# A graph attention layer: Pool waits for ring slots once per four groups in place of once per group

## The diff under test

For n of 16 and more, only groups whose number is a multiple of four wait, and they wait for three counts more than before: for the slots of groups n to n + 3.

```diff
+RELEASE = 4
...
             def gather(n):
                 s = room_of(n % SLOTS)
...
-                if n >= SLOTS:
-                    pool.wait_ge(agg_ready, n - SLOTS + 1)
+                if n >= SLOTS and n % RELEASE == 0:
+                    pool.wait_ge(agg_ready, n - SLOTS + RELEASE)
                 for j in range(TILES if n < NG - 1 else LAST_TILES):
                     pool.indirect_dma_start(...).then_inc(kv_landed[s], 16)
```

## The computation

```python
Q = (x @ WQ).reshape(N, H, dh); K = (x @ WK).reshape(N, H, dh); V = (x @ WV).reshape(N, H, dh)
Eh = (edge_attr @ WE).reshape(-1, H, dh)
score = K[src] * Q[dst] / sqrt(dh) * Eh
score = exp(clip(score.sum(-1, keepdims=True), -5.0, 5.0))
wV = segment_sum(V[src] * score, dst);  Z = segment_sum(score, dst)
h = x + (wV / (Z + ATTN_EPS)).reshape(N, D)
gnn = (h - mean) * rsqrt(var + BN_EPS) * gamma + beta      # mean, var over the nodes
out = layernorm(x + gnn)                                   # over the 128 values of a node
```

## Where the time went without the edit

| | |
|---|---|
| time, median of 3 runs | 2190.44 us (2188.55 to 2192.96) |
| profiled execution: its own time, its span | 2190.8 us, 2188.9 us |
| PE busy | 1781.3 us (81%) |
| DVE busy | 1747.8 us (80%) |
| POOL busy | 1626.5 us (74%) |
| ACT busy | 806.9 us (37%) |
| mean granted TensorE clock | 0.752 of full speed |

### One profiled run, no edit

One profiled execution on the slowest core, in us unless ns is written; L12 is line 12 of the kernel. 1 busy time (PEld: TensorE's weight loads), 2 busy tenths in 40 slices (PEclk: granted clock), 3 DMA queues, 4 the chain that ended last, 5 costly groups with the idle time before them and its releaser, 6 DMA issues.

```text
span 2188.9 us, 41354 instructions
## 1 busy us (share of the span) xinstructions
PE 1781.3 (81%) x10834; PEld 1539.7 (70%) x10834; DVE 1747.8 (80%) x3730; ACT 806.9 (37%) x1872; POOL 1626.5 (74%) x1700
## 2 busy tenths in 40 slices
PE   8878789788777877877887887887888787788886
PEld 7767667667666766766776776776777676677675
DVE  6598878788787787888878888788787887878867
ACT  2443433333333343333333334334333333433316
POOL 7677777777777777777777777777777777777745
PEclk9986867777777686787777778678677777767768
DMA  9877666676766766676766676667676667667654
GB/s 358 294 225 211 205 197 200 213 200 198 213 203 188 211 205 202 199 210 193 208 201 202 197 214 199 202 199 214 192 206 203 202 196 217 200 185 209 197 186 118
DMA packets 250944, 452.45 MB, mean 207 GB/s; under 512 B 98126, under 2 KB 105758, under 8 KB 250144
## 3 DMA queue, kind: packets, MB, share of 16 engines
q1 hardware_dynamic: 171696, 235.83, 35.5%
q0 software_dynamic: 79088, 215.20, 33.7%
HBM read 420.87 MB, written 29.98 MB: 206 GB/s over the span
## 4 chain that ended last, share of the span: by engine, by line
PE 39%; DVE 37%; issue 14%; DVEq 5%; POOL 3%; DMA 1%; ACT 1%; SPq 0%; POOLq 0%; ACTq 0%
PE agg_ps L826 10%; PE aux_ps L838 8%; PE eh_ps L818 8%; DVE kq L1136 8%; DVE ssum L1139 7%; DVE kq L1130 6%; DVE ring L990 5%; PE agg_ps L828 4%; DVEq L1069 4%; PE qe_ps L809 3%; POOL ring L543 3%; DVE z_live L1089 2%; PE aux_ps L723 2%; DVE z_live L1093 2%; DVE onehot L1065 2%
## 5 line engine op out<-in xcount | busy, mean ns | idle before, releaser
L543 POOL DMA_INDIRECT ring<-kv_rows,src_t x1621 | 1545.4, 953 | 502.9 <-issue 480.3
L818 PE MATMUL eh_ps<-we_sb,ea 128*128 128x128 f32 x3328 | 626.0, 348 | 187.8 <-DVE kq L1136 187.0
L818 PEld LDWEIGHTS eh_ps<-we_sb,ea 128*128 128x128 f32 x3328 | 556.4, 253 | 205.4 <-issue 113.5
L826 PE MATMUL agg_ps<-onehot,ring 128*128 128x42 f32 x3328 | 537.5, 322 | 183.6 <-DVE ring L990 183.6
L826 PEld LDWEIGHTS agg_ps<-onehot,ring 128*128 128x128 f32 x3328 | 523.5, 239 | 223.3 <-issue 193.3
L621 ACT ACTIVATE qe_ps<-sclip 128x32 f32<-128x32 f32 x416 | 83.6, 201 | 1274.7 <-DVE sclip L1141 1251.4
L1130 DVE TENSOR_TENSOR kq<-ring,qe_ps 128x512 f32<-128x512 f32 x416 | 280.2, 673 | 241.8 <-PE qe_ps L809 167.1
L1136 DVE TENSOR_TENSOR kq<-kq,eh_ps 128x512 f32<-128x512 f32 x416 | 286.1, 688 | 51.1 <-PE eh_ps L818 7.2
L616 ACT ACTIVATE ohT<-ohT,ones 126x512 bf16<-126x512 bf16 x416 | 300.2, 722 | 13.5
L1139 DVE TENSOR_REDUCE ssum<-kq 128x32 f32<-128x512 f32 x416 | 285.4, 686 | 14.3
L614 ACT ACTIVATE ohT<-rel_wide,minus_w 126x512 bf16<-126x512 bf16 x416 | 294.9, 709 | 0.0
(11 more groups left out here) (146 smaller groups left out, 1022.2 us busy)
## 6 DMA issues: line engine op xcount, KB each, us to landing
ea<-in_edgeT SPq DMA_DIRECT2D x416, 256.0 KB
rel_wide<-rel_rows SPq DMA_DIRECT2D x208, 256.0 KB, 4.3
ring<-kv_rows,src_t POOLq DMA_INDIRECT x1621
q_win<-q_rows SPq DMA_DIRECT2D x416, 31.5 KB
kv_rows<-ring SPq DMA_DIRECT2D x24, 512.0 KB, 10.8
q_rows<-q_st SPq DMA_DIRECT2D x27, 360.0 KB, 3.1
ring<-in_xT SPq DMA_DIRECT2D x12, 512.0 KB, 8.5
xq<-in_xT SPq DMA_DIRECT2D x25, 240.0 KB
```

The costliest lines, as they stand in the source:

```text
L543: pool.indirect_dma_start(out=kv[:, s, j, :], out_offset=None, in_=kv_rows, in_offset=bass.IndirectOffsetOnAxis(ap=src_t[:, n * TILES + j: ...
L818: last = pe.matmul(eh_ps[s % 2][:, j * P:(j + 1) * P], ea[:, s % EARS, j * P:(j + 1) * P], we_sb[:, :], start=True, stop=True)
L826: pe.matmul(msg_ps[s % 2], kv[:, room_of(s), j, D:KV], onehot[:, s % 8, j, :], start=(j == 0), stop=(j == TILES - 1))
```

## Measured

About level: a run takes 0.36% more time than it did.

| | before | after |
|---|---|---|
| time, median | 2190.33 us (11 runs, 2185.5 to 2193.25) | 2197.96 us (10 runs, 2193.03 to 2199.97) |
| ratio after / before | | 1.0036, 95% interval 1.0026 to 1.0047 |
| span of the profiled execution | 2188.9 us | 2196.9 us |
| POOL busy | 1626.5 us | 1625.5 us |
| DVE busy | 1747.8 us | 1747.7 us |

What follows compares the result with a forecast made beforehand. The prediction saw the edge loop bound by a near tie between Pool's back-to-back gathers and PE and DVE. Nothing saved and a start stall shifting gathers 10.8 us gave 2190.4 + 10.8 = 2201 us, range 2195 to 2204; slower 0.90.

Steps and rivals of the forecast that it cites:

- The removed waits save nothing: Pool's edge loop: dropping 300 of 400 waits saves nothing, since first gathers behind a wait show the same 0.30 us idle.
- One stall at group 16 and none at group 20: Start of the edge loop: group 16's first gather starts at 112.6, 10.9 us late; group 20 brings no second stall.
- Pool has no slack to regain it: Pool after the stall: it never has slack to regain the delay, so all later gathers are some 10.8 us late.
- The shift reaches the end nearly whole: Last turn: DVE already waited for gathers and PE's z turn follows in the chain, so 2190.4 + 10.8 = 2201 us.
- The strongest way to the other side: Rival, not slower: last-turn slack plus 300 x 0.03 = 9 us saved, about 2191 us; same 0.07, faster 0.03.

## Afterwards

### Why the prediction was right, and which term was too large

The main cause of the 7.6 us is one stall of Pool at the start of the edge loop. Its first gather of group 16 now waits for four summed groups in place of one: it starts at 114.05 us in place of 101.73. The experiments ran on what is taken to be a second chip, where the kernel before took 2185.9 us. With single waits put back for groups 16 to 63 alone, and 264 of the 300 waits still left out, the kernel took 2184.4 us there. With the stall alone put into the kernel before, by letting group 16 wait for four summed groups, it took 2194.4 us, and with a stall until eight groups are summed 2209.2 us.

- **The removed waits save nothing: right.** The prediction read this from an idle time of 0.30 us in front of gathers with and without a wait. The rows that it names show 0.42 us in front of the first gather of group 16, where the wait was real, and 0.30 us only in front of the second. Over groups 16 to 415 of the same trace the reading holds: 0.306 us on the average in front of the first gather of a group, 0.305 us in front of the others. With 264 waits fewer and no stall the ratio was 0.9995 (0.9985 to 1.0005), and the mean distance of gathers was 1.2542 us, between the 1.2530 and the 1.2547 us of two kernels with all waits and a stall. A saving of up to 3.3 us lies within that interval.
- **One stall at group 16 and none at group 20: right, and its size nearly.** It was put at 10.9 us, from the fourth sum's end at 112.3. In the profiled execution of the changed kernel that end came at 113.8, mostly since the edge loop began 1.2 us later, and the start moved by 12.3 us. In the experiments the stall alone measured 9.6 us beyond the usual gap, and the changed kernel with ten gathers left out had 9.8 us at group 16. Its size hangs on how far Pool's first gathers are ahead of the first four groups, which differs between executions: in these three the first gather started at 71.1, 75.3 and 72.1 us, and the fourth sum ended at 113.8, 114.6 and 111.7 us.
- **Pool has no slack to regain it: right.** The 5.02 us per group that the prediction gives for Pool's pace are 5.03 us over the whole run, and nothing hangs on the difference. Behind the stall Pool sat idle for little but its 0.30 us between gathers (8 waits on PE share 15.6 - 13.2 = 2.4 us) over 2,000 us, and its last gather started 11.5 us later than before. The trace has Pool at 0.95 us busy per gather and the landing later still: the last gather of group 406 ended on Pool at 2069.83 us in the kernel before (2068.88 + 0.95), and DVE was released at 2073.72. That is as the Trainium skill describes it in Perfetto Trace Analysis, section What "DMA-bound" means: the slices on the issuing engine's track are the making of descriptors, not the movement of data. The trace agrees in that the landing comes later; what Pool does in its 0.95 us it doesn't show.
- **The shift reaches the end nearly whole: this term was too large.** The prediction had 10.8 us at the end; 7.6 were measured (5.7 to 10.3 by the interval). The two profiles show how a shift of 11.5 us at the last gathers became one of 8.0 us in the span, in two steps. First, in the kernel before, group 406 waited 2.17 us for a gather that DVE got 3.9 us behind the end of its issue; at the eight waits of this kind in that trace this delay was between 2.0 and 5.4 us. After the change group 406 started without a wait, 9.7 us later and not 11.5. Second, from there the chain goes through PE, which sums group 406, transposes the z sums (L838, now L839), sums group 407 and spreads Q for group 409. The windows of PE below give the stretch in us, its length, PE's busy time, the granted clock as a share of 2.4 GHz, and the share and rate of the DMA engines. The first line is of the kernel before, the second of the kernel after:

```profile
2077.50:2092.70 15.20, 15.13 (x69) 0.50 0.51 156
...
2087.20:2100.10 12.90, 12.90 (x69) 0.61 0.54 165
```

With PE at 1.2 GHz throughout in the one (0.50) and partly at 2.4 in the other (0.61), the same 69 instructions took 2.2 us less from PE's first sum to DVE's next start: group 409 started 7.4 us later, not 9.7. The rows of DVE at group 409, before and after:

```profile
2092.77 0.69 DVE L1130 TENSOR_TENSOR kq<-ring,qe_ps 128x512 f32<-128x512 f32 x1 [7.26 <-PE qe_ps L809]
...
2100.21 0.69 DVE L1131 TENSOR_TENSOR kq<-ring,qe_ps 128x512 f32<-128x512 f32 x1 [3.44 <-DMA ring<-kv_rows,src_t]
```

The second row ends with the landing of group 409's gather, while the chain that ended last goes through PE's Q spread, which ended at 2100.1 too: the two came within about 0.1 us, and the profile doesn't settle which was last.

No run shows that the change set the clock in this stretch, and it can go the other way: in the prediction's terms this part of the outcome is luck. In the experiments, the kernel with single waits for groups 16 to 63 and then the kernel with the stall alone (four groups) show there:

```profile
2073.70:2085.80 12.10, 12.10 (x69) 0.66 0.54 164
...
2083.60:2098.70 15.10, 15.06 (x69) 0.50 0.50 154
```

There group 406 started 9.9 us later with the stall, and group 409 13.0 us later. So this one stretch moves the end by up to 3 us between executions. In the medians somewhat less than the stall arrived, measured against the kernel before: 8.5 us (4.6 to 9.6) for a stall of 9.6 us, and 23.3 us (19.5 to 26.9) for one of 26.2 (26.48 - 0.30), about nine tenths in both, though the intervals hold the whole stall too. So the mechanism held, and the term that was too large is the share of the shift that reaches the end: seven tenths of 10.8 us were measured where nearly all was expected. The size of the stall in the changed kernel's runs without a profile isn't known, so how the missing 3 us divide between a smaller stall, slack in the last turn and the clock there stays open.

- **The strongest way to the other side** needed 0.03 us of saving per wait, which no row showed, and slack in the last turn. The saving isn't there, and a stall of 26.2 us cost 23.3 us, so the slack is a few us at most.

### What to carry to other kernels

Here an engine that issues back to back for the whole kernel, and that others wait for at the end, had no spare time anywhere, also not 2,000 us earlier. In such a kernel look for every wait on it, and at the start of the pipeline first, where the buffers are all full and nothing has been released yet. Waiting for several buffers at once cost time exactly there. When ten gathers were left out behind the stall, Pool had its lead back, and the same merged waits took 0.6 and 7.3 us at the next two places. If waits are to be merged, merge them only once the releases are well ahead, and first look whether a gap with a wait in it is longer than one without; here both were 0.30 us.

### What the runs showed of the hardware that was not expected

A few ns in one repeated instruction may add up to what a change is worth. The median gather took 949 ns in both profiles of the first comparison and 946 ns in the four of the experiments, and 1,621 x 3 ns is 4.9 us. The kernel before took 2190.3 us in the one and 2185.9 us in the other, 4.4 us less. No profile of the kernel before was taken beside the experiments, so this is a match of two numbers and not a test.

PE and DVE were also about 5 us later in the changed kernel from group 46 on (DVE's key product at 309.93 against 304.72 us), while Pool was still 45 us ahead of them and nobody waited for it. The end didn't follow from it: against the kernel with single waits for groups 16 to 63, DVE was 3.2 us late at group 46 with a stall until four groups are summed and 2.7 us with one until eight are, but the spans grew by 13.1 and 23.9 us. PE's granted clock from 200 to 260 us was 0.69 in the changed kernel and in the one with the stall for four groups, and 0.74 in the kernel before and in the one with single waits at the start, but 0.81 with ten gathers left out, where Pool stalled too. Where the 5 us came from was not tried.
